# Cutting an image transform into six pieces, moving softmax units and quantising weights on GpSimd in a convolution-attention kernel

## What was changed

The transform's four steps become six, for heads 1 and 2 spread over the products from (h-1, 5) to (h, 2). `soft_exp` of a unit stands ahead of the evacuation in its product, `probs` at that product's end, and the next unit's `soft_max` behind it. The quantising of the feed-forward weights goes from VectorE after product (1, 0) to GpSimd after product (0, 6), unchanged in what it computes.

```diff
-XF_FREE = (2, 4, 6, 7)
+XF_FREE = (2, 2, 4, 4, 6, 7)
...
-    early = {(0, 0): [("w", HALF), ("qk", 0, 1), ("comb", TWO), ("xf", 0, 1)], (0, 1): [("xf", 0, 2)], (0, 2): [("xf", 0, 3)], (0, 5): [("xf", 1, 0)],
-             (1, 0): [("xf", 1, 1)], (1, 5): [("xf", 2, 0)], (2, 0): [("xf", 2, 1)]}
+    early = {(0, 0): [("w", HALF), ("qk", 0, 1), ("comb", TWO), ("xf", 0, 1), ("xf", 0, 2)],
+             (0, 1): [("xf", 0, 3), ("xf", 0, 4)],
+             (0, 2): [("xf", 0, 5)], (0, 5): [("xf", 1, 0)], (0, 6): [("xf", 1, 1)],
+             (1, 5): [("xf", 2, 0)], (1, 6): [("xf", 2, 1)]}
-            (0, 3): [("raw", 1, 1)], (0, 4): [("raw", 1, 3)], (1, 1): [("xf", 1, 2)], (1, 3): [("xf", 1, 3), ("raw", 2, 1)],
-            (1, 4): [("raw", 2, 3)], (2, 1): [("xf", 2, 2)], (2, 3): [("xf", 2, 3)],
+            (0, 3): [("raw", 1, 1)], (0, 4): [("raw", 1, 3)], (0, 5): [("strip", 2)], (0, 6): [("xf", 1, 2), ("strip", 3)],
+            (1, 0): [("xf", 1, 3)], (1, 2): [("raw", 2, 1)],
+            (1, 3): [("raw", 2, 3)], (1, 6): [("xf", 2, 2)], (2, 0): [("xf", 2, 3)], (2, 6): [("strip", 4)]}
-    mid = {(0, 3): [("raw", 1, 0)], (0, 4): [("raw", 1, 2)], (1, 3): [("raw", 2, 0)], (1, 4): [("raw", 2, 2)]}
+    mid = {(0, 3): [("raw", 1, 0)], (0, 4): [("raw", 1, 2)], (1, 2): [("raw", 2, 0)], (1, 3): [("raw", 2, 2)]}
...
             out.append(("conv", h, k, 0))
+            if h and k in (1, 2):
+                out.append(("xf", h, k + 3))
+            if h and 1 <= k < 5:
+                out.append(("soft_exp", 4 * h - 5 + k))
             if h or k:
                 out.append(("evac", h - (k == 0), (k - 1) % NP))
-            out += early.get((h, k), [])
-            if h and 1 <= k < 5:
-                out.append(("soft_max", 4 * h - 5 + k))
-            out += mid.get((h, k), [])
+            out += early.get((h, k), []) + mid.get((h, k), [])
...
             if h and 1 <= k < 5:
-                out.append(("soft_exp", 4 * h - 5 + k))
-            if h and 2 <= k < 6:
-                out.append(("probs", 4 * h - 6 + k))
+                out.append(("probs", 4 * h - 5 + k))
             out += late.get((h, k), [])
-            if h == 1 and k == 0:
-                out += [("image_bias",), ("quantise",)]
+            if h and k < 4:
+                out.append(("soft_max", 4 * h - 4 + k))
+            if (h, k) == (0, 6):
+                out.append(("quantise",))
+            elif (h, k) == (1, 0):
+                out.append(("image_bias",))
...
                 elif step == 1:
                     stepped(flat(rx, 0, 2), flat(gx, 1, 3), -0.5, flat(gx, 2, 4))
+                elif step == 2:
                     stepped(pl[:, TWO, :], rx[:, 0, :], 2.0, rx[:, 1, :])
                     stepped(pl[:, MTWO, :], rx[:, 0, :], -2.0, rx[:, 1, :])
-                elif step == 2:
+                elif step == 3:
                     stepped(flat(dx, 1, 4), flat(dx, 1, 4), -4.0, flat(dx, 3, 6))
                     stepped(flat(rx, 0, 2), flat(dx, 1, 3), -0.5, flat(dx, 2, 4))
+                elif step == 4:
                     stepped(pl[:, ONE, :], rx[:, 0, :], 1.0, rx[:, 1, :])
                     stepped(pl[:, MONE, :], rx[:, 0, :], -1.0, rx[:, 1, :])
```

More of the change, by code:

```diff
@@ L117, in order @@
     out += [("w", ZERO), ("spin_raw", 16), ("qk", 0, 0), ("low", ZERO), ("comb", HALF)]
-    early = {(0, 0): [("w", HALF), ("qk", 0, 1), ("comb", TWO), ("xf", 0, 1)], (0, 1): [("xf", 0, 2)], (0, 2): [("xf", 0, 3)], (0, 5): [("xf", 1, 0)],
-             (1, 0): [("xf", 1, 1)], (1, 5): [("xf", 2, 0)], (2, 0): [("xf", 2, 1)]}
-    late = {(0, 0): [("comb", MTWO)], (0, 1): [("comb", ONE), ("strip", 0)], (0, 2): [("comb", MONE), ("bias",), ("strip", 1)],
-            (0, 3): [("raw", 1, 1)], (0, 4): [("raw", 1, 3)], (1, 1): [("xf", 1, 2)], (1, 3): [("xf", 1, 3), ("raw", 2, 1)],
-            (1, 4): [("raw", 2, 3)], (2, 1): [("xf", 2, 2)], (2, 3): [("xf", 2, 3)],
-            (0, 5): [("strip", 2)], (0, 6): [("strip", 3)],
-            (2, 6): [("strip", 4)]}
-    mid = {(0, 3): [("raw", 1, 0)], (0, 4): [("raw", 1, 2)], (1, 3): [("raw", 2, 0)], (1, 4): [("raw", 2, 2)]}
+    early = {(0, 0): [("w", HALF), ("qk", 0, 1), ("comb", TWO), ("xf", 0, 1), ("xf", 0, 2)],
[3 rows of a table added]
+    late = {(0, 0): [("comb", MTWO)], (0, 1): [("comb", ONE), ("strip", 0)],
+            (0, 2): [("comb", MONE), ("bias",), ("strip", 1)],
+            (0, 3): [("raw", 1, 1)], (0, 4): [("raw", 1, 3)], (0, 5): [("strip", 2)], (0, 6): [("xf", 1, 2), ("strip", 3)],
+            (1, 0): [("xf", 1, 3)], (1, 2): [("raw", 2, 1)],
+            (1, 3): [("raw", 2, 3)], (1, 6): [("xf", 2, 2)], (2, 0): [("xf", 2, 3)], (2, 6): [("strip", 4)]}
+    mid = {(0, 3): [("raw", 1, 0)], (0, 4): [("raw", 1, 2)], (1, 2): [("raw", 2, 0)], (1, 3): [("raw", 2, 2)]}
     prep = 0
@@ L539, in _, with quantise @@
             e.memset(s_ring.rearrange("p k (y c) -> p k y c", c=KH)[:, :, 0:WIN + 2:WIN + 1, :], 0.0).then_inc(ring_ok, 1)
+            def quantise():
+                e.wait_ge(w_in, 16 * NW)
+                e.tensor_copy(s_w1q, s_w1, saturate=False)
+                e.tensor_copy(s_w2q, s_w2, saturate=False)
+                e.tensor_copy(s_b1q, s_b1, saturate=False)
+                e.tensor_copy(s_b2q, s_b2, saturate=False).then_inc(quant_ok, 1)
+                e.wait_ge(quant_ok, 1)
+                e.tensor_copy(s_w1b, s_w1q)
+                e.tensor_copy(b1q[:, :], s_b1q)
+                e.tensor_copy(b2q[:, :], s_b2q)
+                e.tensor_copy(s_w2b, s_w2q).then_inc(quant_ok2, 1)
             def strip_part(t):
@@ L586, in ffn_out @@
                 e.tensor_tensor(xo[:, t % 2, :], x1[:, t * CP:(t + 1) * CP], y16, ALU.add).then_inc(o_ok, 1)
-            run({"qk": qk, "strip": strip_part, "tok_t": rstd, "tok_split": tok_split,
+            run({"qk": qk, "quantise": quantise, "strip": strip_part, "tok_t": rstd, "tok_split": tok_split,
                  "ln2": lambda t: rstd(NCH + t), "ffn_out": ffn_out})
@@ L1196, in bias @@
                  .then_inc(bias_ok, 1)
[L1198 to L1209, removed]
             def qk(h, k):
@@ L1387, in ffn_bias @@
                 e.tensor_scalar(y16, y16, b2q[:, 0:1], None, ALU.add).then_inc(y16b_ok, 1)
-            run({"taps_dve": single, "largest": largest, "scales": scales, "xfp": first_part, "comb": combine, "w": weights_low, "low": low, "xf": transform, "bias": bias, "quantise": quantise, "qk": qk,
+            run({"taps_dve": single, "largest": largest, "scales": scales, "xfp": first_part, "comb": combine, "w": weights_low, "low": low, "xf": transform, "bias": bias, "qk": qk,
                  "evac": evac, "soft_max": soft_max, "soft_exp": soft_exp, "probs": probs, "windows": windows,
```

## The program it belongs to

```python
qkv = jnp.einsum('oc,bchw->bohw', w_qkv, gn(x)) + b_qkv
qk = jnp.concatenate([q * scale, k], axis=1)            # per head
attn = conv(qk, w_dm, padding=3) + b_dm + bias_table    # 49 logits a pixel
attn = softmax(attn, axis=2)
out = sum(window(v) * attn); x = x + w_proj @ out + b_proj
...
t = t + linear_attention(ln(t))
h = relu(qlinear(ln(t), W1, b1)); t = t + qlinear(h, W2, b2)   # W, b rounded to 5-bit exponent, 2-bit mantissa
```

## Baseline

| | |
|---|---|
| median of 3 runs | 299.63 us |
| the profiled execution's own time | 300.61 us |
| its span on the slowest core | 298.9 us (cores 296.2 to 298.9) |
| TensorE matmul busy | 261.9 us, 88% |
| VectorE busy | 215.5 us, 72% |
| ScalarE busy | 134.5 us, 45% |
| GpSimd busy | 69.1 us, 23% |
| chain that ended last | TensorE 48%, VectorE 31%, issue 7% |

### Profiler output for the unedited kernel

One profiled execution on the slowest core, in us unless ns is written; L12 is line 12 of the kernel. 1 busy time (PEld: TensorE's weight loads), 2 busy tenths in 40 slices (PEclk: granted clock), 3 DMA queues, 4 the chain that ended last, 5 costly groups with the idle time before them and its releaser, 6 DMA issues.

```text
span 298.9 us, 5550 instructions; the slowest of 8 cores (296.2 to 298.9 us)
## 1 busy us (share of the span) xinstructions
PE 261.9 (88%) x2115; PEld 172.2 (58%) x2115; DVE 215.5 (72%) x518; ACT 134.5 (45%) x256; POOL 69.1 (23%) x100
## 2 busy tenths in 40 slices
PE   1997969899998699996998888989999997999883
PEld 0434546655666355774676467668888654554541
DVE  2586699954988678878688966576778552579962
ACT  0048132654661425233234554447666520077882
POOL 8502000211211201221112020042222321134442
PEclk9997798999999799999799995779999999999998
DMA  6720000000000000000000000000000000000111
GB/s 164 192 54 2 0 1 0 2 0 2 1 0 0 2 0 2 2 0 0 2 0 0 2 2 1 3 0 2 4 0 2 3 2 0 0 3 23 48 39 54
DMA packets 3682, 4.62 MB, mean 15 GB/s; under 512 B 2246, under 2 KB 3303, under 8 KB 3607
## 3 DMA queue, kind: packets, MB, share of 16 engines
q1 hardware_dynamic: 3656, 4.27, 5.7%
HBM read 3.07 MB, written 1.20 MB: 14 GB/s over the span
## 4 chain that ended last, share of the span: by engine, by line
PE 48%; DVE 31%; issue 7%; ACT 5%; POOL 5%; DMA 2%; POOLq 0%; DVEq 0%; ACTq 0%
PE bank L685 11%; PE bank L597 7%; PE bank L757 6%; PE bank L786 6%; PE bank L775 5%; PE bank L664 3%; POOL trs L574 3%; DVE pl L1149 3%; DVE al L1286 2%; DVE exw L1277 2%; DMA x<-in_x 2%; DVE rx L1149 2%; DVE tst L1307 2%; PE bank L646 2%; DVE mx L1260 2%
## 5 line engine op out<-in xcount | busy, mean ns | idle before, releaser
L685 PE MATMUL bank<-qkh,wch 128*98 128x419 f16 x156 | 55.8, 358 | 0.1
L685 PE MATMUL bank<-qkl,wch 128*98 128x419 f16 x156 | 55.3, 354 | 0.0
L685 PE MATMUL bank<-qkh,wcl 128*98 128x419 f16 x156 | 55.1, 353 | 0.0
L568 POOL TENSOR_TENSOR qkl<-pl,qkh 128x465 f16<-128x465 f32 x18 | 19.5, 1084 | 107.9 <-ACT qkh L876 107.9
L1291 DVE TENSOR_TENSOR vl<-bank,vh 100x388 f16<-100x388 f32 x49 | 25.2, 558 | 11.6 <-ACT vh L876 11.4
L832 PE MATMUL bank<-w1t 96*128 96x384 bf16 x156 | 31.6, 326 | 0.0
L597 PE MATMUL bank<-x 96*128 96x512 bf16 x73 | 25.0, 498 | 6.5 <-DMA x<-in_x 6.5
L685 PEld LDWEIGHTS bank<-qkh,wch 128*98 128x98 f16 x156 | 20.2, 129 | 12.0 <-issue 3.1
L973 ACT ACTIVATE ex<-ex,sc 98x392 f32<-98x392 f32 x12 | 7.5, 623 | 40.3 <-DVE ex L1263 40.3
L685 PEld LDWEIGHTS bank<-qkh,wcl 128*98 128x98 f16 x156 | 20.2, 129 | 9.4
L685 PEld LDWEIGHTS bank<-qkl,wch 128*98 128x98 f16 x156 | 20.1, 129 | 7.7
(11 more groups left out here) (194 smaller groups left out, 539.6 us busy)
## 6 DMA issues: line engine op xcount, KB each, us to landing
out<-xo SPq DMA_DIRECT2D x7, 168.0 KB, 2.1
ah<-in_L_conv_w_dm SPq DMA_DIRECT2D x1, 600.2 KB
pl<-in_L_conv_w_dm SPq DMA_DIRECT2D x1, 600.2 KB, 13.0
x<-in_x SPq DMA_DIRECT2D x1, 504.0 KB, 5.6
x<-in_x SPq DMA_DIRECT2D x1, 336.0 KB, 6.2
x<-in_x SPq DMA_DIRECT2D x2, 168.0 KB, 7.1
ws<-in_L_ffn_W SPq DMA_DIRECT2D x2, 144.0 KB
ws<-in_L_conv_w_qkv SPq DMA_DIRECT2D x1, 108.0 KB
```

Of the source, the lines that this page charges most:

```text
L568: e.tensor_tensor(qkl[:, k, :], pl[:, k, :], qkh[:, k, :], ALU.subtract).then_inc(qk_lo, 1)
L685: last = e.matmul(conv_bank(gg), wt[:, weight(k, part), y * 2 * NO:(y + 1) * 2 * NO], rhs, start=(part == 0 and y == 0 and term == 0), sto ...
```

## A guess before measuring

It took TensorE and VectorE, both nearly full in the convolution stage, as the bound, VectorE's order setting TensorE's waits. With 10.5 us out and 10 us in, about 0.6 us faster, it forecast 299.0 us, between 294.5 and 303.0 us.

## On the chip

Run time went up by 1.0%.

The changed kernel took 303.47 us (median of 4) beside 299.81 us before: ratio 1.0102, 95% interval 1.0062 to 1.0142. One execution of the four, 320.59 us, was disturbed on one die and is left out of the ratio.

The account below looks back on a forecast made before the run.

Parts of the forecast that it names:

- The old order's waits: Convolution stage: two softmax transposes wait for `al`, 7.0 us in all, and slow clock loses about 1.7 us each time.
- The new waits: TensorE, convolution stage: about 1.5 us before the first softmax transpose, 2 to 3 in product 1, near 2 before head 2.
- The sum: Convolution stage: old waits and slow clock 10.5 us out, new waits 10 us in; about 0.6 us faster.
- the way to the other side: Product 1: its 2.5 us waits also drop the clock, 1.7 us each, giving 302.5 us; slower by over 0.2% had 0.40.
- A loop of 6.2 us against 5.7 us of TensorE work in a product: Each softmax unit loops inside one product, 6.2 us against 5.7 us of TensorE work; near 7.5 us with transform pieces inside.
- 2.1 us of quantising off VectorE: Between the `pl` pair and first row maximum, VectorE loses 2.1 us of work; part returns where GpSimd's copies disturb it.
- The transform costs the same, cut and moved: Convolution stage, VectorE: the transform's cost stays the same; it is only cut into pieces and moved.
- The range: Whole kernel: 294.5 to 303.0 us around 299.0; faster by over 0.2% 0.47, within 0.2% 0.13, slower 0.40.

## Looking back

### Why the prediction was wrong

The forecast was 299.0 us, a little faster, within 294.5 to 303.0 us. Measured were 303.47 us against 299.81 us, ratio 1.0102; the same kernel timed again gave 1.0069.

The main cause is that the softmax units' steps were moved, so that TensorE and VectorE wait for each other inside one product. Moved alone in the kernel before they cost 1.7% (ratio 1.0170, 305.9 us), and with them put back in the changed kernel the loss is gone (0.9973, interval 0.9944 to 1.0002). The quantising on GpSimd alone gave 0.9992 and the transform in six pieces alone 0.9993: neither can be told from nothing.

How it costs: before, the transpose of a unit's probabilities stood one product behind `exw`, the result of VectorE that it reads. Now it stands at the end of the same product, and the next unit can't begin before it. TensorE waits for VectorE's `exw` (four waits, 6.2 us in the two heads), and then VectorE waits for TensorE's transposes and ScalarE's copy (11.5 us, 4.6 before). In all TensorE waits 11.4 us in place of 8.6 in the same 90 us of core 0, 2.8 us more; the two heads take 3.2 us more (94.2, 91.0 before).

The clock neither made this loss nor took it away. The old order lost 3.6 us by it in the two heads on five cores of eight (a fall in each, as the granted clock shows) and 5.4 us on the other three; the new one lost 3.5 us on seven, all in head 2, and 6.7 us on one. In head 1, where the new order kept full speed, it was still 0.7 us slower; beside one core of the old order (with the other two parts of the change in) that kept full speed too, it was 1.9 us slower (43.9 and 41.95 us). With the gap of 2.7 us in head 2 filled by spare matmuls the clock stayed up there, head 2 took 48.45 us in place of 50.3, and the kernel 300.44 us (ratio 0.9991). So the fall in head 2 is worth 1.9 us, and without it the two heads are still 1.3 us slower than before.

Point by point:

- *The old order's waits: 7.0 us for `al` (the low half of the transposed probabilities), and 1.7 us of slow clock twice.* Rightly read; on three cores of eight the clock cost 3.5 us in head 1.
- *The new waits: 1.5 us ahead of head 1's first unit, 2 to 3 us in product 1, under 1 us in most others, near 2 us ahead of head 2.* They came nearly so: 1.5 us; 2.1 and 2.7 us; 0.8 and 0.6 us in head 2's later products; 2.5 us. One of 1.2 us ahead of head 2's first unit was missed. Together 11.4 us, against 10.
- *The sum: 10.5 us out (old waits and slow clock), 10 us in (new waits), 0.6 us faster.* Here it failed: the 3.4 us of slow clock were taken out with the old waits, and nothing was put in for the clock behind the new ones. The fall behind the new waits stood only as the way to the other side, at 302.5 us. The runs showed that this term hardly changes, 3.6 us before and 3.5 after on most cores. With 3.4 us put in, the prediction's own sum gives about 3 us slower, and the two heads measured 3.2 us slower. Where the fall comes was missed too: the 2.1 us wait in head 1 brought none on fifteen cores of sixteen, the one in head 2 a longer one (0.58 over 8 us on core 0).
- *A loop of 6.2 us against 5.7 us of TensorE work in a product.* The order of size was right (waits of 0.8 and 0.6 us in products 3 and 4 of head 2). That the same closed loop also makes VectorE wait was not counted, though VectorE had little to spare: it was busy 56.4 of the 72 us from 92 to 164 us on core 0 of the changed kernel.
- *2.1 us of quantising off VectorE, part of it lost again to GpSimd's copies.* Moved alone it shortened head 1 by 0.15 us and left the time as it was. VectorE's own waits in the two heads of core 0 grew by 1.8 us (13.7 to 15.5), which is most of the 2.1 us. That the copies themselves slow VectorE was not shown.
- *The transform costs the same, cut and moved.* Right: alone it gave 0.9993.
- *The range.* Its upper end, 303.0 us, lay only 0.5 us above the case in which the clock falls behind the waits of product 1.

### What to carry to other kernels

When a chain runs through several engines, leave a whole step of the pacing engine between producing a value and using it; closing the chain inside one step turns each engine's latency into a wait of the other, even where the work on either is unchanged. Price a wait of TensorE with the clock that may fall behind it, in the new schedule as in the old one, and don't take several short waits for better than two long ones before that is added up. Where a short gap can't be removed, filling it with matmuls whose output is overwritten can be worth trying: 11 of them in each of two places took the changed kernel's ratio from 1.0102 to 0.9991. Of these 1.1%, about 3.3 us, 1.9 us are read in the two heads of the median core; where the rest comes from was not settled. The filling was not tried in the kernel before.

### What the runs showed of the hardware

The same waits don't bring the clock down alike on all cores. In the changed kernel the wait of 2.5 to 2.7 us for `exw` in head 2 was followed by the lower level on all eight cores, in both profiled executions. On six of them it lasted for nearly 7 us. On the two others it lasted half as long, and these had had a fall of the same length behind the 2.5 us wait at the head's start, where the six had none. The loss by the granted clock is the same (3.5 and 3.4 us), but head 2 took 50.3 us on the six and 49.0 us on the two. So the place of a fall counts: with the later gap filled, the early fall came alone on one core (1.9 us lost by the clock), and its head 2 took 48.44 us beside 48.45 us on the cores that had none.

A wait of 2.1 us in head 1 was followed by a fall on one core of sixteen: core 7, where head 1 took 47.1 us in place of 43.9:

```profile
88.00:96.00 8.00, 5.89 (x24) 4.16 (x24) 6.15 (x15) 5.32 (x8) 1.07 (x1) 0.63 0.00 0
```

The Trainium skill ("TensorE: Matmul & The Clock Gate", Part 1) says that the window in which the chip looks at activity is free-running and does not begin with the kernel. That cores with the same program and the same waits part ways agrees with it.

A VectorE operation with both inputs in SBUF takes longer beside a GpSimd operation. Core 7 of the changed kernel, VectorE and then GpSimd:

```profile
76.31 1.34 DVE L1254 TENSOR_TENSOR lg<-ev 98x392 f32<-98x392 f32 x1
...
162.91 0.56 DVE L1254 TENSOR_TENSOR lg<-ev 98x392 f32<-98x392 f32 x1
```

```profile
76.16 1.08 POOL L586 TENSOR_TENSOR qkl<-pl,qkh 128x465 f16<-128x465 f32 x1 [4.50 <-ACT qkh L894]
...
79.49 1.79 POOL L549 CAST ws<-ws 128x288 fp8e5<-128x288 f32 x1
...
82.87 2.04 POOL L554 CAST ws<-ws 128x288 bf16<-128x288 fp8e5 x1
```

The same addition took 1.34 us beside `qkl` and 0.56 us alone. On core 0 it took 1.34 us beside `qkl` in the kernel before too. The Trainium skill ("GPSIMD Engine Reference", Specifications) says that GpSimd shares its SBUF interfaces with VectorE, with contention for instructions with two SBUF inputs; this trace agrees. GpSimd's casts vary too: the 128x288 one to fp8e5 took 1.79 us here and 0.75 us with the quantising moved alone; the cause was not looked for.
